# The last expert layer of a six-layer kernel: routing of 12 token tiles ahead of the other 20, and 72 expert tiles instead of 71

**Trace summary.** How to read it: one execution, slowest core, us unless ns; L and a number is a source line. 1 busy time by engine, 2 the same in 40 slices (tenths; PEclk the granted TensorE clock), 3 DMA queues, 4 the chain that set the end, 5 groups by cost and what they waited for, 6 DMA issues and landing times. The chain is left out here.

```text
span 1189.1 us, 30833 instructions
## 1 busy us (share of the span) xinstructions
PE 1086.3 (91%) x11280; PEld 910.5 (77%) x11280; DVE 792.0 (67%) x1772; ACT 648.1 (55%) x1175; POOL 565.2 (48%) x540
## 2 busy tenths in 40 slices
PE   6979999999999999699999999998799987999980
PEld 4766666778999977578888888887567767899980
DVE  6776998562322343368888888887488977766772
ACT  4515777484566534155566666665378752466540
POOL 4762332205665576375433333333334440777775
PEclk9999999599999999899999999999899988999995
DMA  8005220201223231100000000000011015233442
GB/s 207 10 11 194 55 57 23 88 2 45 79 76 78 75 113 43 42 11 2 0 0 0 0 0 0 0 0 1 5 24 19 18 60 193 66 90 85 95 113 81
DMA packets 59533, 61.30 MB, mean 52 GB/s; under 512 B 12240, under 2 KB 48464, under 8 KB 58928
## 3 DMA queue, kind: packets, MB, share of 16 engines
q1 hardware_dynamic: 49904, 42.18, 12.0%
q0 software_dynamic: 8640, 17.71, 6.2%
q10 hardware_dynamic: 896, 0.17, 0.1%
HBM read 42.33 MB, written 15.60 MB: 49 GB/s over the span
## 5 line engine op out<-in xcount | busy, mean ns | idle before, releaser
L1658 POOL DMA_INDIRECT f_xn<-f_xn_rows,f_source x142 | 136.1, 958 | 142.5 <-DVE f_source L1822 79.0
L2056 PE MATMUL f_bank<-f_xT,f_w_tile 128*128 128x128 f32 x1136 | 151.2, 276 | 0.0
L1671 POOL DMA_INDIRECT f_rows<-f_slots_y,f_slots x128 | 123.2, 963 | 56.9 <-issue 37.5
L2067 PE MATMUL f_bank<-f_w_down,f_hidden 128*128 x1136 | 149.5, 275 | 0.0
L2056 PEld LDWEIGHTS f_bank<-f_xT,f_w_tile 128*128 128x128 f32 x1136 | 139.4, 193 | 0.0
L2067 PEld LDWEIGHTS f_bank<-f_w_down,f_hidden 128*128 128x128 f32 x1136 | 138.0, 192 | 0.0
L1079 POOL TENSOR_TENSOR ret_rstd<-ret_var,ret_minus_half 128x8 f32<-128x8 f32 x32 | 52.7, 1647 | 157.6 <-DVE ret_var L1119 157.2
L909 PEld LDWEIGHTS a_mixed_psum<-a_v_diag,a_probT 128*64 128x64 f32 x2048 | 65.8, 138 | 59.1 <-ACT a_probT L861 43.6
L769 POOL TENSOR_TENSOR X<-X,a_mixed 128x128 f32<-128x128 f32 x64 | 29.2, 456 | 154.7 <-DVE a_mixed L802 151.3
L810 DVE TENSOR_REDUCE a_top<-a_scores 128x16 f32<-128x1024 f32 x64 | 78.3, 1224 | 32.2 <-PE a_scores L894 30.9
L1952 ACT ACTIVATE f_w_tile<-f_w_up 128x512 f32 x142 | 87.6, 619 | 20.2 <-DVE f_owner L1847 18.4
(11 more groups left out here) (290 smaller groups left out, 2699.4 us busy)
## 6 DMA issues: line engine op xcount, KB each, us to landing
f_slots_y<-f_y_out SPq DMA_DIRECT2D x70, 128.0 KB, 1.9
a_v_rows<-in_ctx SPq DMA_DIRECT2D x16, 256.0 KB, 4.0
f_xn_rows<-f_xn SPq DMA_DIRECT2D x16, 256.0 KB, 6.6
f_w_up<-in_f_up SPq DMA_DIRECT2D x1, 2560.0 KB, 8.9
f_w_down<-in_f_down SPq DMA_DIRECT2D x1, 2560.0 KB, 15.4
f_xn<-f_xn_rows,f_source POOLq DMA_INDIRECT x142, 2.6
X<-in_x SPq DMA_DIRECT2D x4, 512.0 KB, 6.3
kv_ctxT<-in_ctxT SPq DMA_DIRECT2D x8, 256.0 KB, 5.7
```

The lines of the kernel that those rows point to most:

```text
L1658: pool.indirect_dma_start(out=x_in[:, s % RING, :], out_offset=None, in_=xn_rows[:, :], in_offset=bass.IndirectOffsetOnAxis(ap=source[:, s ...
L1671: pool.indirect_dma_start(out=rows[m % len(rows)][:, t, n, :], out_offset=None, in_=slots_y[0:whole[part] * P, :], in_offset=bass.Indirect ...
L2056: last = pe.matmul(bank_h[m % 3][:, j * P:(j + 1) * P], w_tile[m % W_RING][:, j * P:(j + 1) * P], xT[m % 3][:], start=True, stop=True)
L2067: last = pe.matmul(bank_y[m % 2][:, 0:D].unsqueeze(1), hidden[m % 3][:, j, :], w_down[:, bass.ds(expert + E0, 1), j, :], start=(j == 0), s ...
```

**Timings so far.**

| | us |
|---|---|
| median of three runs | 1193.56 |
| the profiled execution | 1190.92 (span in the profile 1189.1) |
| last layer, from its first load | 971.96 to the end |
| busy from 1008 to 1055 (47 us) | PE 43.97, DVE 33.41, ACT 24.94, POOL 34.27 |
| busy from 1100 to 1154 (54 us) | PE 53.94, DVE 41.95, ACT 31.00, POOL 41.01 |
| busy from 1154 to 1189 (35 us) | PE 0.00, DVE 9.33, ACT 0.00, POOL 18.90 |

**Computes.**

```python
def _L1_ffn_ref(x, Wg, bg, W1, b1, W2, b2):
    gate_scores = jax.nn.softmax(x @ Wg + bg, axis=-1)
    topk_scores, topk_idx = jax.lax.top_k(gate_scores, TOP_K)      # 2 of 8 experts
    topk_scores = topk_scores / (jnp.sum(topk_scores, axis=-1, keepdims=True) + 1e-08)
    onehot = jax.nn.one_hot(topk_idx, NUM_EXPERTS, dtype=x.dtype)
    combine_w = jnp.einsum('bsk,bske->bse', topk_scores, onehot)
    output = jnp.zeros_like(x)
    for e in range(NUM_EXPERTS):
        h = jax.nn.gelu(x @ W1[e] + b1[e])                         # 128 -> 512
        y = h @ W2[e] + b2[e]                                      # 512 -> 128
        output = output + y * combine_w[..., e:e + 1]
    return output
...
    x = x + _L1_ffn_ref(_layernorm(x, axis=-1), L1_ffn_Wg, ...)
    return x
```

**Patch.**

`ffn1`, a call of the shared `ffn_phase`, is replaced by a function of its own, `last_ffn_phase`. The choice, the counting and the slot numbers of the first 12 token tiles (`choose(0)`, `first_slots`, `hot`, `sources_first`) are done ahead of those of the other 20 (`choose(1)`, `later_slots`), which come next on VectorE, still before the loop. Instead of the general layout each expert gets exactly one tile that the first 12 tiles share with the rest, and 72 expert tiles are run. Moved: the combine weights (`pairs`) from before the loop to iterations 10 to 15; the hot matrices to iterations 0 to 4, the second list from iteration 7 to 6; the owners of the tiles from 17 on to iterations 7 to 9; six output groups instead of four are added in the loop, at 45, 50, 56, 61, 66 and 71; the load of `w_down` from ahead of the stores of `xn_rows` to behind them. The bound on how far the gathers run ahead changes from 8 to 32 tiles to 17 to 32.

```diff
 
+LAST_PARTS = (12, 8, 8, 4)
+LAST_TILES = slot_tiles(TILES) + 1
+LAST_HOT = (0, 1, 2, 3, 4)
+LAST_LISTED, LAST_OWNERS, LAST_PAIRS = 6, 7, 10
+LAST_AHEAD = (17, 15)
+LAST_ADDED = (45, 50, 56, 61, 66, 71)
+PREFIX_AT = 24
+FILL_START, FILL_LISTS, FILL_BETWEEN, FILL_PREFIX, FILL_LOOP = 16, 20, 2, 30, 50
...
+def last_ffn_phase(g):
...
+    part_tiles, M = LAST_PARTS, LAST_TILES
+    parts, T0 = len(part_tiles), part_tiles[0]
+    SEGMENTS = parts + 1
+    LATER = TILES - T0
+    early = (TOP_K * T0 * P - EXPERTS * (P - 1) + P - 1) // P
+    whole = [TOP_K * sum(part_tiles[:part + 1]) + EXPERTS for part in range(parts)]
...
+    lots = in_lots(M, (1, 1, 3, 4))
...
+            def _(sp):
+                sp.dma_start(gate_w[:], dram["L1_ffn_Wg"]).then_inc(S["gate_loaded"], 16)
+                for dst, src in loads:
+                    sp.dma_start(dst, src).then_inc(S["loaded"], 16)
+                sp.dma_start(w_up[:], dram["f1_up"]).then_inc(S["up_loaded"], 16)
+                by_partition = xn_rows.rearrange("(p t) d -> p t d", t=TILES)
+                for q in range(GROUPS):
+                    sp.wait_ge(S["xn_ready"], GTILES * (q + 1))
+                    sp.dma_start(by_partition[:, GTILES * q:GTILES * (q + 1), :], xn[:, GTILES * q:GTILES * (q + 1), :])\
+                        .then_inc(S["rows_stored"], 16)
+                sp.dma_start(b_up[:], dram["L1_ffn_b1"]).then_inc(S["up_loaded"], 16)
+                sp.dma_start(w_down[:], dram["f1_down"]).then_inc(S["down_loaded"], 16)
+                sp.dma_start(b_down[:], dram["L1_ffn_b2"].partition_broadcast(P)).then_inc(S["down_loaded"], 16)
+                for n, (begin, size) in enumerate(stores):
...
+            @block.gpsimd
+            def _(pool):
+                statistics.gpsimd(pool)
+                pool.memset(all_ones[:], 1.0).then_inc(S["constants_set"], 1)
+                pool.memset(ones_row[:], 1.0).then_inc(S["constants_set"], 1)
+                pool.memset(running[0][:, 0:1], 0.0).then_inc(S["constants_set"], 1)
+                pool.memset(running[1][:, 0:1], 0.0).then_inc(S["constants_set"], 1)
+                pool.memset(until[:, 0:1, :], 0.0).then_inc(S["constants_set"], 1)
+                pool.memset(tiles[:, 1:2, :], float(P)).then_inc(S["constants_set"], 1)
+                for n, (begin, size) in enumerate(lots):
+                    if n == 0:
+                        pool.wait_ge(S["rows_stored"], 16 * GROUPS)
+                    pool.wait_ge(S["source_ready"], 1 if begin + size <= early else 2)
+                    need(pool, S["xT_in_psum"], begin + size - LAST_AHEAD[0] - LAST_AHEAD[1] * (begin + size) // M)
+                    for s in range(begin, begin + size):
+                        pool.indirect_dma_start(
+                            out=x_in[:, s % RING, :], out_offset=None, in_=xn_rows[:, :],
+                            in_offset=bass.IndirectOffsetOnAxis(ap=source[:, s:s + 1], axis=0)).then_inc(landed[n], 16)
...
+                def choose(lot, at):
+
+                    first, second = chosen[:, 0, at, :], chosen[:, 1, at, :]
+                    dve.wait_ge(S["logits_in_psum"], at.stop)
+                    seq(dve.tensor_tensor(logit[:, at, :], bank_l[lot], per_token(gate_b, at), ALU.add))
+                    one_hot_of_max(first, logit, top, likely, at)
+                    dve.sem_inc(S["exp_in"], 1)
+                    seq(dve.scalar_tensor_tensor(out=score[:, at, :], in0=first, scalar=-BIG, in1=logit[:, at, :],
+                                                 op0=ALU.mult, op1=ALU.add))
+                    one_hot_of_max(second, score, rec, key, at)
+                    dve.tensor_tensor(both[:, at, :], first, second, ALU.add).then_inc(S["both_ready"], 1)
+
+                flat = lambda ap: ap[:].rearrange("p e t -> p (e t)")
+
+                def scan_counts(lot, size):
+                    dve.wait_ge(S["counts_in_psum"], lot + 1)
+                    seq(dve.tensor_tensor_scan(running[lot][:, 1:], ones_row[:, 0:EXPERTS * size],
+                                               bank_c[lot].rearrange("p e t -> p (e t)"), 0.0, ALU.mult, ALU.add))
+
+                def number_slots(lot, at):
+
+                    seq(dve.tensor_tensor(position[lot][:], position[lot][:], beyond[lot][:], ALU.add))
+                    seq(dve.tensor_tensor(picked[:, :, at, :], position[lot][:].rearrange("p e t -> p t e").unsqueeze(1)
+                                          .to_broadcast([P, TOP_K, at.stop - at.start, EXPERTS]), chosen[:, :, at, :],
...
+                def first_slots():
+
+                    scan_counts(0, T0)
+                    start = in_front[0][:, :, 0]
+                    then(dve.scalar_tensor_tensor(out=count[:, :, 0], in0=up_to[0][:, :, T0 - 1], scalar=-BELOW_HALF,
...
+                def later_slots():
+
+                    scan_counts(1, LATER)
+                    start = in_front[1][:, :, 0]
+                    ends = [first_tile[k + 1] - T0 - 1 for k in range(1, parts)]
+                    step = ends[1] - ends[0]
+                    assert ends[:-1] == list(range(ends[0], ends[0] + step * (parts - 2), step))
+                    seq(dve.tensor_tensor(base[:], start, first_count[:], ALU.subtract))
...
+                def sources_first():
+
+                    dve.wait_ge(S["hot_used"], front)
+                    dve.tensor_scalar(source[:, 0:early], bank_s[0][:, 0:early], MIDDLE, None, ALU.add)\
+                        .then_inc(S["source_ready"], 1)
+                    then(dve.tensor_copy(mixed[:], bank_s[0][:, early:whole[0]]))
+
+                def sources_rest():
+
+                    dve.wait_ge(S["hot_used"], GROUPS)
+                    seq(dve.scalar_tensor_tensor(out=source[:, early:whole[0]], in0=bank_s[1][:, 0:whole[0] - early],
+                                                 scalar=MIDDLE, in1=mixed[:], op0=ALU.add, op1=ALU.add))
+                    dve.tensor_scalar(source[:, whole[0]:M], bank_s[1][:, whole[0] - early:M - early], MIDDLE, None, ALU.add)\
+                        .then_inc(S["source_ready"], 1)
+
+                dve.wait_ge(S["loaded"], 16 * len(loads))
+                choose(0, FIRST_LIST)
+                dve.wait_ge(S["constants_set"], 6)
+                first_slots()
+                for q in range(front):
+                    hot(q)
+                owner_column(0, 2)
+                sources_first()
+                owners(0, 0, early)
+                seq(dve.tensor_tensor(first_count[:], up_to[0][:, :, T0 - 1], in_front[0][:, :, 0], ALU.subtract))
+                choose(1, SECOND_LIST)
+                seq(dve.tensor_copy(slots[:, :, FIRST_LIST], slot[:, :, FIRST_LIST]))
+                later_slots()
+
...
+                held = {}
+                for s in range(M + 4):
+                    if s < M:
+                        wait_owner(dve, s)
+                        held[s] = owner_of(mybir.EngineType.DVE, s)
+                        dve.wait_ge(S["xT_in_psum"], s + 1)
+                        need(dve, S["up_done"], s - 2)
+                        dve.tensor_copy(xT[s % 3][:], bank_x[s % 2][:, 0:P]).then_inc(S["xT_ready"], 1)
...
+                            need(dve, stored[n % Y_RING], 16 * (n // Y_RING))
+                        dve.tensor_tensor(y_out[n % Y_RING][:, at:at + 1, :], bank_y[m % 2][:, 0:D].unsqueeze(1),
+                                          b_down[:, bass.ds(held.pop(m), 1), :], ALU.add).then_inc(S["y_ready"], 1)
+                    if s in LAST_HOT:
+                        hot(front + LAST_HOT.index(s))
+                    if s == LAST_LISTED:
+                        sources_rest()
+                    if s == LAST_OWNERS:
+                        owner_column(1, SEGMENTS)
+                    if s == LAST_OWNERS + 1:
+                        seq(dve.tensor_copy(slots[:, :, SECOND_LIST], slot[:, :, SECOND_LIST]))
+                    if s == LAST_OWNERS + 2:
+                        owners(1, early, M)
+                    pairs(s - LAST_PAIRS)
+                    for m, begin in enumerate(LAST_ADDED):
+                        if s in range(begin, begin + 4):
+                            add_rows(dve, m, s - begin)
+                for m in range(len(LAST_ADDED), GROUPS):
+                    for quarter in range(4):
+                        add_rows(dve, m, quarter)
...
+                def prefix(lot, at):
+                    pe.wait_ge(S["both_ready"], lot + 1)
+                    if lot == 0:
+                        pe.wait_ge(S["constants_set"], 6)
+                        pe.wait_ge(S["loaded"], 16 * len(loads))
+                    counts = both[:, at, :].rearrange("p t e -> p e t")
+                    pe.matmul(bank_p[lot], before[:], counts, start=True, stop=True)
+                    pe.matmul(bank_c[lot], all_ones[:], counts, start=True, stop=True).then_inc(S["counts_in_psum"], 1)
+
+                def collect(q):
+
...
+                warm(FILL_START)
```

(27 more changed lines are left out.)

**Predicted.** The prediction took GpSimd's gathers behind the second list to set the end: 2 us gained at that list and 4 us lost waiting for expert tile 64, +2 us on 1193.6. It predicted 1195 us, range 1186 to 1203.

**After the run.** Run time went up by 0.7%.

The changed kernel takes 1.007 of the time of before, 95% interval [1.0041, 1.0099], about 8 us more. That ratio counts only the runs within 1.5% of their kernel's fastest, and by this rule 7 of the 20 runs before the change fall out and none of the 20 after it. Over all 20 runs of each, which scatter over 16 to 22 us (1182.66 to 1198.44 after, 1175.69 to 1197.72 before), the medians are 1190.23 us after and 1191.12 us before and the means 1190.3 and 1188.4; the two fastest runs lie 7.0 us apart and the two longest 0.7. So the whole time alone leaves the size of the effect open, between nothing and 8 us. The last layer by itself is the better measure, though it comes from one profile of each kernel.

A forecast was written before the change was run, and what follows sets the result against it.

The forecast's parts named there:

- what sets the end: Last stage: GpSimd's back-to-back gathers, every 1.25 us, set the end; it moves with the second list, 119 gathers behind it.
- the earlier first gather is off the path: GpSimd: first gather estimated at 998, 9 us earlier, but after 17 early gathers it idles about 9 us.
- the second list 2 us sooner: Before GpSimd's late gathers: second list one loop iteration earlier, near 1028, for a gain of 2 us, not 9.
- Gain at this point: 2 us: At the second list: the gain from its coming one iteration earlier, 2 us rather than the first gather's 9 us.
- the waits on output group 0: VectorE after iteration 45: ready about 75 us behind the second list, group 0 landing at 81 us, a wait of 6 us.
- half absorbed by TensorE's lead: Expert loop, iteration 45: TensorE's lead of two iterations takes half the 6 us wait; the rest delays expert tile 64.
- The forecast's 4 us: GpSimd's output gathers: it stands about 4 us because delayed expert tile 64's store releases group 5.
- its slower case: Expert loop: VectorE's waits at iterations 45 and 71 stop TensorE in full and its clock falls after them, 1202 us.
- The other half of that case: Expert loop: VectorE's wait at iteration 71 also stops TensorE in full, with its clock falling after; part of the 1202 us.
- -2 + 4 = +2 us: Whole time: 2 us gained at the second list, 4 us lost to GpSimd's stand, on 1193.6 us.
- slower: Whole time: the outcome class of a slower changed kernel, given a chance of 0.26.
- within 0.5%: Whole time: the outcome class of a change within 0.5%, given a chance of 0.47.

**Why the prediction held in its range and was too small in its sum.**

**The main cause.** The last layer of the changed kernel takes 224.8 us instead of 217.1 (the ratio of the whole time is 1.007, [1.0041, 1.0099]). 6.2 of the 7.7 us arise because VectorE asks for the first output group at iteration 45 of the expert loop, 6.46 us before that group has landed. Expert tile 64 is written 7 us later for it, and GpSimd, whose gathers set the end, stands for 6.0 us before the first gather that needs this tile. With the additions alone put back to iterations 53, 58, 64 and 69 the last layer fell from 224.8 to 218.0 us; with the early additions alone put into the old kernel it rose from 217.1 to 222.6 us. The new routing with the old additions costs under 1 us (218.0). The other 1.5 us come from the second list, which comes later for 20 filling transposes and a slower clock before the loop (below). The delay has the same size in both routings because the first group's landing hangs on the second list as well: VectorE goes on 80.2 us after that list's first gather in the changed kernel, and 80.0 us in the old one with the early additions, although it waits 6.46 us in one and 8.51 us in the other.

**Right: what sets the end.** The forecast was that the end follows the second list plus 119 gathers at 1.25 us each. In every kernel without a gap the last gather came 147.8 to 148.5 us after the first of that list; 118 steps of 1.25 us are 147.5.

**Right: the earlier first gather is off the path.** It was forecast that GpSimd would idle about 9 us after its 17 early gathers; it idled 8.68 us. With these gathers held back by 4.9 us the layer took 223.8 us instead of 224.8; the 1.0 us less came with a second list that was 1.3 us sooner.

**Wrong: the second list 2 us sooner.** "Gain at this point: 2 us" is the first step that failed: after the layer's first load the list came at 59.5 us, before the change at 58.1. The first gather was forecast 9 us ahead and came 6.2 us ahead. The loop was to begin as before, 40 us after the first load (1012 less 971.96); it began at 43.1. I had left out that TensorE is now on this path. It ran the transposes and gate products of this prelude at a granted clock of 0.50, and the 20 filling transposes behind them took 4.4 us, while VectorE stood 2.7 us for the collection after them. The profiles separate the two. With the fill the list came at 59.4 to 59.5 us where the prelude's transposes took a median of 454 ns, and at 58.3 us where they took 308 ns; without the fill at 56.7 us (454 ns) and 55.9 us (307 ns). So the fill costs 2.4 to 2.9 us and the slow clock 0.7 to 1.3 us. Before the change the transposes took 306 ns: at the same clock and without the fill the list comes 2.2 us sooner, as the forecast had it.

**Right in kind, too small in size: the waits on output group 0.** The forecast wait of 6 us at iteration 45 was 6.46. The forecast let TensorE's two iterations of work in hand take half of that wait, so that tile 64 comes 3 us late and GpSimd stands 4 us. This step, "half absorbed by TensorE's lead", failed. The lead was real, TensorE idled 4.0 of 6.46 us, but then it ran at a granted clock of 0.50 and lost 2.7 us more. That the clock is what takes the lead back is read from the traces: with the fill alone taken out TensorE idled as long (4.1 us), its clock was back at 1.00 4.2 us after it resumed instead of 5.3 us, and the tiles 50 to 63 came 6.0 us late instead of 6.7.

So tile 64 came 7 us late and not 3, and GpSimd stood 6.0 us, 5.7 of them beyond the usual 0.3, instead of 4. The forecast's 4 us don't follow from its 3, and it counted no slack. Before the change tile 64 was written 6.0 us ahead of the gather that needs it, and 2.9 us would have been enough, so 3.1 us of delay would have cost nothing. The new kernel loses 2.3 of these 3.1 us without any wait, as its tile 64 comes later against the second list (115.1 us behind it with the additions put back, 112.9 us before). 6.9 + 2.3 - 3.1 makes 6.1 us, near the 5.7 measured. The forecast had put this fall of the clock into its slower case; it belonged in the likely one. The other half of that case was wrong: the wait at iteration 71, 6.52 us, costs next to nothing. With that addition alone moved behind the loop the layer took 224.3 us.

The sum was to be -2 + 4 = +2 us. It was +1.5 for the list and +6.2 from there to the last gather, +7.7 us. The predicted 1195 us lies 4.8 us above the measured median of 1190.23 although the forecast change was too small: the 20 runs of the kernel before had a median of 1191.12 us, 2.4 us lower than the three that the forecast started from, and the medians don't show the loss of the layer. So the range, 17 us wide, held by luck as much as by the sum, in which one term had the wrong sign and the other was too small by a third; by the ratio of 1.007 the outcome was "slower", which had a chance of 0.26, and not "within 0.5%".

**How the landing was sized.** A group was taken to land 2.4 us after its last gather is issued; here VectorE went on 2.5 us after (1106.18 to 1108.66). The forecast took the 2.4 us from the last gather in the trace of before. The Trainium skill, "DMA: Bandwidth & Descriptors", section "Anatomy of one DMA — SWDGE (gpsimd) path", fits 2.0 us plus bytes over 436e3 for such a transfer, an estimate of 2.15 us for the 64 KB of one gather. The trace of the changed kernel has 2.6 us as the median of 143 of them, and the measurement decides.

**Open.** How much of the 7.7 us the whole time really pays isn't settled by the runs. No run held the clock up through the wait at iteration 45, so what the clock costs there is read from traces and not from an experiment of its own. Whether a second list that is made ahead of the loop would turn the head start into time wasn't tried.

**What to carry to other kernels.**

When one engine issues work back to back to the end, count what it still has to issue behind its last forced wait: only moving that wait moves the end, and an earlier start in front of it is idle time. A wait put into a loop at a fixed iteration must be checked against the landing of its data with the pace of both sides, and a loop that keeps TensorE full should never be the side that comes early. Count a stop of TensorE at its whole length even if it has work in hand, as long as the trace shows the clock to fall after it.

**What the hardware showed that was not expected.**

Part of the scatter in the total time comes from TensorE's clock, some 725 us before the last layer begins. From 215 to 245 us, in code that no kernel here touches, the granted clock was 0.64 and 0.68 in the profiles before and after, and 1.00 with the additions back:

```profile
215.00:245.00 30.00, 30.00 (x139) 24.09 (x140) 19.41 (x62) 19.12 (x54) 4.54 (x6) 0.64 0.23 81
```

```profile
215.00:245.00 30.00, 30.00 (x133) 22.65 (x134) 18.67 (x59) 19.88 (x53) 0.74 (x5) 0.68 0.14 52
```

```profile
215.00:245.00 30.00, 30.00 (x182) 22.02 (x182) 25.12 (x77) 26.12 (x69) 2.96 (x6) 1.00 0.20 72
```

TensorE was busy in all of the stretch in each of them. The last layer's first load then came at 971.96 and 968.88 against 959.19 us. That is more than the change is worth, and why its own layer had to be timed. It isn't the whole of it: of the other five profiles one had 0.77 there and its first load at 967.07, and four had 1.00 with the load at 957.82, 958.18, 961.06 and 965.52.

The prelude of the last layer shows the same in small. With the same instructions its transposes took a median of 454 ns in the changed kernel, which ran at 0.50 from 969 to 995 us though TensorE was always busy, and of 308 ns with the additions back, where the clock was 1.00 from 965 to 970, six microseconds into the layer, and 0.50 again from 975 to 980, behind five microseconds in which TensorE was busy for 1.20 us:

```profile
975.00:980.00 5.00, 5.00 (x30) 5.00 (x30) 5.00 (x21) 2.52 (x10) 1.96 (x7) 0.50 1.02 334
```

```profile
965.00:970.00 5.00, 5.00 (x52) 5.00 (x51) 5.00 (x21) 4.50 (x18) 2.28 (x7) 1.00 1.04 338
```

The Trainium skill, "TensorE: Matmul & The Clock Gate", section "What's actually happening", says that the number of slow matmuls at a start is "run-variable" for the same kernel. These two traces agree in kind, with medians of 454 against 308 ns for the same 32 transposes.
